# Values split by VectorE in the first attention, cross attention's outputs turned behind the scores and split by GpSimd

**Trace summary.** How to read it: one execution, slowest core, us unless ns; L and a number is a source line. 1 busy time by engine, 2 the same in 40 slices (tenths; PEclk the granted TensorE clock), 3 DMA queues, 4 the chain that set the end, 5 groups by cost and what they waited for, 6 DMA issues and landing times.

```text
span 1352.8 us, 58480 instructions
## 1 busy us (share of the span) xinstructions
PE 1104.6 (82%) x26129; PEld 775.7 (57%) x26129; DVE 956.0 (71%) x2040; ACT 676.5 (50%) x1285; POOL 494.8 (37%) x478
## 2 busy tenths in 40 slices
PE   3999968787677767988999498777899989789786
PEld 1444434665566656776788244367567764587333
DVE  4589782786777666885998522889677767776664
ACT  0352122455344535675777104455577766566661
POOL 0274713684368424862443181689000000000100
PEclk9999989899788978998999799979999999899897
DMA  9020210001010101010001463647400007798450
GB/s 369 26 101 7 87 63 24 25 14 35 10 45 17 35 4 48 17 56 18 0 0 50 168 247 148 241 168 281 183 2 1 2 1 293 252 343 321 166 201 16
DMA packets 22774, 138.15 MB, mean 102 GB/s; under 512 B 4784, under 2 KB 9776, under 8 KB 15488
## 3 DMA queue, kind: packets, MB, share of 16 engines
q1 hardware_dynamic: 17328, 127.58, 25.9%
q0 software_dynamic: 5328, 8.95, 1.9%
HBM read 130.72 MB, written 5.80 MB: 101 GB/s over the span
## 4 chain that ended last, share of the span: by engine, by line
PE 46%; DVE 23%; issue 11%; ACT 7%; POOL 7%; DMA 5%; DVEq 0%; POOLq 0%; ACTq 0%
DVE ring L1860 7%; PE ps_s L768 7%; DMA ring<-in_wstream 4%; PE ps_pt L778 3%; PE ps_pt L790 3%; POOL sorted_d L482 3%; PE ps_s L1124 3%; POOL arena L517 2%; PE ps_pt L1154 2%; PE ps_o L1168 2%; PE ps_vh L1168 2%; DVE arena L1679 2%; PE ps_s L748 2%; PE ps_vh L635 2%; PE ps_o L910 2%
## 5 line engine op out<-in xcount | busy, mean ns | idle before, releaser
L1310 ACT ACTIVATE arena<-ps_s 128x512 f32<-128x512 f32 x264 | 153.1, 594 | 56.9 <-PE ps_s L768 55.7
L768 PE MATMUL ps_s<-wph,arena 64*30 64x64 f16 (+1 forms) x11264 | 169.4, 213 | 10.0 <-issue 9.4
L768 PEld LDWEIGHTS ps_s<-wph,arena 64*30 64x30 f16 x11264 | 143.4, 97 | 42.1 <-issue 39.4
L1860 DVE SCALAR_TENSOR_TENSOR ring<-ring,keysT 128x1024 f16<-128x1024 f32 x108 | 124.9, 1219 | 53.4 <-ACT keysT L1377 53.4
L482 POOL DMA_INDIRECT sorted_d<-arena,rowidx x128 | 128.3, 1002 | 33.6 <-issue 33.0
L517 POOL TENSOR_TENSOR arena<-ring 128x480 f16<-128x480 f32 (+1 forms) x88 | 91.2, 1058 | 101.7 <-DVE arena L1792 98.4
L517 POOL TENSOR_TENSOR arena<-arena 128x480 f16<-128x480 f32 (+1 forms) x88 | 91.7, 1062 | 90.2 <-DVE arena L1792 80.6
L530 POOL TENSOR_TENSOR small<-small 128x1 f32<-128x1 f32 (+1 forms) x11 | 6.1, 559 | 319.2 <-DVE small L1567 301.9
L1377 ACT ACTIVATE keysT<-ring 128x1024 f16<-128x1024 f32 x108 | 105.1, 1047 | 27.9 <-DMA ring<-in_wstream 27.9
L1330 ACT COPY arena<-ps_pt 128x256 f32<-128x256 f32 (+1 forms) x88 | 42.2, 479 | 118.4 <-PE ps_pt L790 118.3
L748 PE MATMUL ps_s<-arena 64*30 64x30 f16 x5632 | 68.0, 179 | 35.0 <-issue 26.4
(11 more groups left out here) (417 smaller groups left out, 2690.5 us busy)
## 6 DMA issues: line engine op xcount, KB each, us to landing
ring<-in_wstream SPq DMA_DIRECT2D x50, 2048.0 KB, 8.1
ring<-in_wstream SPq DMA_DIRECT2D x4, 1024.0 KB, 7.6
arena<-keys_d POOLq DMA_DIRECT2D x2, 2048.0 KB, 9.0
arena<-feat_d SPq DMA_DIRECT2D x10, 256.0 KB, 3.7
ring<-feat_d SPq DMA_DIRECT2D x10, 256.0 KB, 5.3
vals<-in_wstream SPq DMA_DIRECT2D x1, 2048.0 KB, 19.2
arena<-in_wstream SPq DMA_DIRECT2D x1, 2048.0 KB, 24.6
sorted_d<-arena,rowidx POOLq DMA_INDIRECT x128, 2.2
```

The source lines that it names most:

```text
L768: mm = nc.tensor.matmul(bank[32 * qd:32 * qd + TROWS, jj * O:(jj + 1) * O], xt[q, par, k, TROWS * a:TROWS * (a + 1)], wph[layer][q, k, hl, :],
L1310: nc.scalar.activation(y_sb[:, u % 2, 512 * i:512 * i + 512], y_bank[i % 2], ACT.Copy, scale=1.0 / WSCALE)\
L1860: V.scalar_tensor_tensor(low[:, q], raw[:, q], WSCALE, high[:, q], ALU.mult, ALU.subtract)\
```

**Timings so far.**

| what | value |
|---|---|
| time, median of 3 runs (lowest to highest) | 1355.72 us (1355.2 to 1356.13) |
| the profiled execution's own time, its span | 1354.61 us, 1352.8 us |
| busy: PE, VectorE, ScalarE, GpSimd | 1104.6, 956.0, 676.5, 494.8 us |
| window 888 to 952 us (xq chunks): PE, VectorE, ScalarE, GpSimd busy | 51.73, 61.84, 38.54, 55.22 us of 64 |
| the same window: granted clock, DMA share, GB/s | 0.96, 0.72, 260 |

**Computes.**

```python
def _L1_xattn_ref(latents, context, Wq, Wk, Wv, Wo):      # 32 heads of 128, 4 key heads
    hidden_states = jnp.concatenate([context, latents], axis=1)
    q = (latents @ Wq).reshape(b, q_len, N_KV_HEADS, N_GROUPS, HEAD_DIM)
    k = (hidden_states @ Wk).reshape(b, kv_len, N_KV_HEADS, HEAD_DIM)
    v = (hidden_states @ Wv).reshape(b, kv_len, N_KV_HEADS, HEAD_DIM)
    scores = jnp.einsum('bqhgd,bkhd->bhgqk', q, k) * scale
    attn = jax.nn.softmax(scores.astype(jnp.float32), axis=-1).astype(q.dtype)
    out = jnp.einsum('bhgqk,bkhd->bqhgd', attn, v)
    return out.reshape(b, q_len, N_HEADS * HEAD_DIM) @ Wo
x = x + _L0_attn_ref(_layernorm(x), wq, wk, wv, wo)       # 16 heads of 64, rotary, causal
x = x + _L0_ffn_ref(_layernorm(x), ...)
x = x + _L1_xattn_ref(_layernorm(x), ctx_4096, Wq, Wk, Wv, Wo)
```

**Patch.** GpSimd splits only the 16 key tiles. VectorE splits the 16 value tiles in four wide pieces of 2048 columns, two ahead of each rope of the first attention. In the cross attention TensorE issues the scores of tile n+2 ahead of the transpose of the result of tile n-2; ScalarE issues the exponential of tile n+1 ahead of the copy of that result, which now goes to a float32 stage in SBUF; GpSimd makes both float16 parts from the stage, in place of ScalarE and VectorE. The third group of transposes waits for the copy and no longer for the low part.

```diff
+        xstage = place(2 * P).rearrange("p (k n) -> p k n", k=2)
...
+        kv_wide = arena[:, ARENA - CHUNK:ARENA - CHUNK + 4 * 256].bitcast(F16).rearrange("p (c n) -> p c n", n=512)
...
             for n in range(AGROUPS):
                 normalise(n)
+            split_kv(12, 16)
             powers(4 + RUNS)
-            split_kv(12, 18)
             powers(5 + RUNS)
-            split_kv(18, 32)
+            def split_out(n):
+                b, h, g = n // 16, n // 4 % 4, n % 4
+                h0 = 8 * h + 2 * g
+                high, low = (soTs[:, i, h0:h0 + 2, 64 * b:64 * b + 64] for i in range(2))
+                src = heads(xstage[:, n % 2, :], 64)
+                pool.wait_ge(S["t_oev"], n + 1)
+                nc.gpsimd.tensor_copy(high, src).then_inc(S["t_ohi"], 1)
+                pool.wait_ge(S["t_ohi"], n + 1)
+                nc.gpsimd.tensor_tensor(low, src, high, ALU.subtract).then_inc(S["t_olo"], 1)
+
+            for n in range(XTILES):
+                split_out(n)
             powers(6 + RUNS)
...
-            pe.wait_ge(S["kv_split"], 32)
+            pe.wait_ge(S["kv_split"], 16)
+            pe.wait_ge(S["kv_wide"], 4)
...
                     if j == 2 and n >= 2:
-                        pe.wait_ge(S["t_olo"], n - 1)
+                        pe.wait_ge(S["t_oev"], n - 1)
...
+                if n + 2 < XTILES:
+                    x_scores(n + 2)
                 if n >= 2:
                     x_out_turn(n - 2)
-                if n + 2 < XTILES:
-                    x_scores(n + 2)
...
             groups(0, AGROUPS, 0.125, "av1", av[:, 512:N])
+            act.wait_ge(S["kv_wide"], 4)
             split_high("base0")
...
             def x_out(n):
-                b, h, g = n // 16, n // 4 % 4, n % 4
                 act.wait_ge(S["t_ot"], n + 1)
-                h0 = 8 * h + 2 * g
-                nc.scalar.copy(soTs[:, 0, h0:h0 + 2, 64 * b:64 * b + 64], heads(x_bank[n % 2][:, 2 * P:3 * P], 64)).then_inc(S["t_oev"], 1)
+                if n >= 2:
+                    act.wait_ge(S["t_olo"], n - 1)
+                nc.scalar.copy(xstage[:, n % 2, :], x_bank[n % 2][:, 2 * P:3 * P]).then_inc(S["t_oev"], 1)
...
+                if n + 1 < XTILES:
+                    x_exp(n + 1)
                 if n >= 2:
                     x_out(n - 2)
-                if n + 1 < XTILES:
-                    x_exp(n + 1)
...
+            def split_wide(i):
+
+                if i < 4:
+                    raw, z = vals[:, 4 * i:4 * i + 4, :], vals16[:, 4 * i:4 * i + 4, :].rearrange("p c (z n) -> p c z n", z=2)
...
+                if i:
+                    dve.wait_ge(S["kv_wide"], i)
+                high = kv_wide[:, 0:raw.shape[1], :]
+                link(V.tensor_copy(high, raw))
+                link(V.tensor_tensor(z[:, :, 0, :], raw, high, ALU.subtract))
+                V.tensor_copy(z[:, :, 1, :], high).then_inc(S["kv_wide"], 1)
...
             for i, v in enumerate((aq, ak)):
+                for c in range(2 * i, 2 * i + 2):
+                    split_wide(c)
                 dve.wait_ge(S["proj_ev"], 2 * i + 2)
...
-            def x_low(n):
-                b, h, g = n // 16, n // 4 % 4, n % 4
-                h0 = 8 * h + 2 * g
-                dve.wait_ge(S["t_oev"], n + 1)
-                z = [soTs[:, i, h0:h0 + 2, 64 * b:64 * b + 64] for i in range(2)]
-                V.tensor_tensor(z[1], heads(x_bank[n % 2][:, 2 * P:3 * P], 64), z[0], ALU.subtract).then_inc(S["t_olo"], 1)
-
             for n in range(XTILES + 2):
-                if n >= 2:
-                    x_low(n - 2)
```

More of the change, by code:

```diff
@@ L265, in build @@
                  "route_max route_exp route_ready routeT_ps routeT_ev dchain "
-                 "wide_hi wide_lo hT_hi hT_lo t_olo g_olo kv_hi kv_lo kv_split proj_lo t_plo t_recip t_row_ev t_ot").split()
+                 "wide_hi wide_lo hT_hi hT_lo t_ohi t_olo g_olo kv_hi kv_lo kv_split kv_wide proj_lo t_plo t_recip t_row_ev t_ot").split()
         S = {n: sem(n) for n in names}
@@ L1932, in _ @@
             layer_norm(0)
+            def split_wide(i):
+                if i < 4:
+                    raw, z = vals[:, 4 * i:4 * i + 4, :], vals16[:, 4 * i:4 * i + 4, :].rearrange("p c (z n) -> p c z n", z=2)
+                else:
+                    h, b = divmod(i - 4, B)
+                    raw = keysT[:, h, b * KV:b * KV + N].rearrange("p (c n) -> p c n", n=512)
+                    z = keys16[:, h, b, 0:2 * N].rearrange("p (c z n) -> p c z n", z=2, n=512)
+                if i:
[4 more added lines that the diff above has]
+                V.tensor_copy(z[:, :, 1, :], high).then_inc(S["kv_wide"], 1)
             dve.wait_ge(S["late_in"], LATE)
             for i, v in enumerate((aq, ak)):
+                for c in range(2 * i, 2 * i + 2):
+                    split_wide(c)
                 dve.wait_ge(S["proj_ev"], 2 * i + 2)
```

**Estimate beforehand.** The prediction took TensorE to set the pace in the cross-attention loop, with neither ScalarE nor VectorE becoming the limit. Its terms summed as 1355.7 - 15 - 9 + 2 = about 1333.5 us, range 1325 to 1344.

**Outcome.** The edit saved 1.4% of the run time.

The changed kernel takes 1336.69 us (median of 4 runs, 1333.97 to 1340.94), the kernel before took 1355.46 us in 4 runs (1354.56 to 1356.13): a ratio of 0.9855, 95% interval 0.9824 to 0.9886. The profiled execution took 1338.96 us, with a span of 1337.1 us.

What follows compares the result with a forecast made beforehand.

Steps and rivals of the forecast that it cites:

- The loop: Cross-attention loop: covering TensorE's wait for ScalarE's row scaling saves 0.46 to 0.55 us in each of 32 steps, about 15 us.
- The chunks ahead of the loop: Weight chunks before the loop, without GpSimd's value tiles: eight xq chunks gain 6.5 us, two base chunks 1.5 us each; 9 together.
- The first attention: Wide splits on VectorE: two don't fit the second gap of 8.38 us; second rope ends 2 to 5 us later, 2 us lost.
- The way by which I saw the time end slower: Whole kernel: strongest way to a slower time, in three parts, giving 1362 us; chance of slower 0.05.
- The first, that the loop's wait moves to the transposes behind the later output copy: Cross-attention loop, part of the slower case of 1362 us: the wait only moves to those transposes; no size of its own.
- The second, that the chunks stay bound by their loads: Chunks ahead of the loop, part of the slower case of 1362 us: they stay bound by loads; no size of its own.
- The third: Ahead of the loop, slower case: GpSimd, slowed by the wide splits, reaches the first normalisation some 6 us late.

**Why the prediction was right, and which terms were off.**

The main cause of the gain is the order of TensorE's instructions in the cross-attention loop. Before, TensorE stood idle for 0.46 us in each step until ScalarE had scaled the rows that it was to transpose next. Now it computes the scores of a later tile meanwhile. The regular step fell from 4.67 to 4.10 us, and the loop with the projection behind it from 199.8 to 188.9 us. With the loop's change alone the kernel took 1344.25 us, 11.5 us less than before; with only the order on TensorE put back in the changed kernel, the wait of 0.46 us and the step of 4.67 us returned, and it took 1352.37 us. So the gain needs this order; whether it would win as much without the other edits of the loop no run shows.

The prediction was a sum of three terms, each with the right sign: 15 us from the loop, 9 us from the chunks ahead of it (its own parts, 6.5 and 3 us, make 9.5), less 2 us in the first attention. Its total of 22 us is near the 18.8 us by which the medians differ, but the stages of the profiles give 16.5 us, and the sizes of the terms were off and partly cancelled. That the time came within 3.2 us of the forecast is in part luck.

- *The loop: 15 us forecast, 10.9 us measured.* The forecast took 0.46 to 0.55 us from each of 32 steps and held that ScalarE doesn't become the limit. The regular step won 0.57 us. But in four steps ScalarE also makes a high part of the next weights. Before, it copied a result ahead of the next exponential, and such a step took 4.67 us like the others. Now the copy stands behind the exponential, comes a microsecond later in these steps, and TensorE waits 0.69 us for it: the step takes 4.96 us, 0.86 us over the regular one, 3.4 us in all. With TensorE's order put back these steps took 4.96 us as well, so their length is not due to that order. The last four transposes of a result have no scores left to cover the wait, and the first comes 0.8 us later in the stage, behind the scores. The output projection took another 1.5 us: from the last transpose of a result to the layer norm 54.6 us in place of 53.1 us. With the loop's change alone it took 52.6 us, so the loop's change by itself is not the cause, and the cause is open.
- *The chunks ahead of the loop: 9 us forecast, 12.3 us measured.* VectorE and GpSimd slow each other when both work in SBUF: VectorE's four subtractions of a chunk took 6.7 us beside GpSimd's splits and 4.63 us without them. The Trainium skill says this in "GPSIMD Engine Reference", Key points: GpSimd shares its SBUF interfaces with VectorE, with contention for VectorE instructions that have two SBUF inputs. The traces here agree with 6.7 against 4.63 us. As forecast, a chunk falls by less than the 2 us that its subtractions lose, as the weights' loads and ScalarE's high parts then come last (from the layer norm ahead of these chunks to 950 us, VectorE's waits for the high parts rose from 0.8 to 8.1 us, ScalarE's for the loads from 4.0 to 10.3 us): the stage of the xq chunks (query weights) won 7.8 us, near the 6.5 us forecast. The base chunks ahead of them (feed-forward weights) won 4.5 us where I took 3 us. The size is that of one execution: with the splits alone the two stages won 10.2 us, with TensorE's order put back 14.3 us.
- *The first attention: 2 us of loss forecast, 6.7 us measured, with the output projection behind it.* That two wide splits wouldn't fit ahead of the second rope (the rotary step of the keys) was right: a split took 5.7 us, the gap was 8.38 us, and the rope ended some 4.8 us later than before, counted from the layer norm. I counted only the wait of TensorE that follows; it was 1.64 us longer than before. Behind this wait TensorE's granted clock fell to a mean of 0.76 for 14 us, and the stretch with the same 40 matmuls took 14.33 us in place of 11.24 us: 3.1 us on top of the longer wait. With the second pair of splits put behind the attention, the wait was 0.38 us as before, the clock stayed at 1.00, the attention took 60.6 us in place of 64.7 us, and the kernel took 1328.64 us. The last 1.7 us of the 6.7 us are of this one execution: the projection behind the attention ran at a mean clock of 0.56 for 3.9 us, while in the kernel with the splits alone, which has the same code there, that stage takes the 21.2 us of before.

The way by which I saw the time end slower had three parts. The first, that the loop's wait moves to the transposes behind the later output copy, came true in the four steps above and cost 3.4 us. The second, that the chunks stay bound by their loads, held only in part: they won 12.3 us all the same. The third didn't come about: GpSimd was slowed by the wide splits as feared, some copies of 0.61 us took 2.56 us, but it finished at 826.6 us, a little over a microsecond ahead of the first normalisation's reciprocal, at 827.7 us. What I missed altogether changed nothing: the first wide split waits 3.07 us for a load (arena<-in_bthr) that VectorE was not held up by before, as it then had nothing to do until the projection. The first pair of splits still ends 2.6 us before the projections of the first rope are there.

What stays open: the runs of one kernel spread by 3 to 16 us here, and the stages that no kernel changed move by some 3 us either way; of that nothing is explained.

**What to carry to other kernels.**

Where an in-order engine begins a step by waiting for a partner's answer to its own last instruction, put work ahead that is long ready. Then look at the steps that hold extra work on the partner: slack that hid it may be gone, here because a copy had moved behind the exponential. When work is moved into an idle gap of another engine, measure the gap against the work as it runs beside its neighbours, and allow for more than its own length where TensorE must wait, for the matmuls behind it may run at the lower clock.

**What the runs showed of the hardware.**

- A wait of only 2.0 to 2.3 us on TensorE, after a stretch at full clock, was followed by matmuls at the lower clock in all three profiles of kernels with the early second pair of splits (mean 0.76, 0.77 and 0.77 over the next 14 us). It isn't the wait's length alone: behind waits of 1.7 to 2.0 us between the groups of the same attention the clock stayed at 1.00 in the kernel before, while in the changed kernel the projection behind them had a stretch of 3.9 us at 0.56.
- VectorE's cast of 2048 columns from float32 to float16 took 1.23 to 1.52 us beside GpSimd, the subtraction of the same width 2.58 to 3.12 us. GpSimd's copy of 512 columns took 0.61 us by itself and up to 2.56 us beside a wide split. Its timeline after shows both; during the first copy VectorE ran the subtraction of a wide split, during most of the second it was idle:

```profile
810.99 2.56 POOL L596 COPY keysT<-arena 128x512 f16<-128x512 f16 x1
...
823.43 0.61 POOL L596 COPY keysT<-arena 128x512 f16<-128x512 f16 x1
```
